# Which engine copies the transposed probabilities out of PSUM: ScalarE and VectorE split by the time in the turn

### What does this kernel compute?

```python
scores = jnp.einsum('bhqd,bhkd->bhqk', q, k) * inv_sqrt_d
scores = scores + attention_mask
scores = jnp.maximum(scores, jnp.finfo(scores.dtype).min)
w = jax.nn.softmax(scores.astype(jnp.float32), axis=-1).astype(q.dtype)
attn_output = jnp.einsum('bhqk,bhkd->bhqd', w, v)
...
a_scores = jnp.einsum('bhqd,bhkd->bhqk', q, a_k) * inv_sqrt_d
a_scores = jnp.tanh(gate) * jax.nn.softmax(a_scores.astype(jnp.float32), axis=-1).astype(q.dtype)
attn_output = attn_output + jnp.einsum('bhqk,bhkd->bhqd', a_scores, a_v)
```

### What does the change do?

Who evacuates a unit no longer depends on its half (units 0 to 7 ScalarE, 8 to 15 VectorE). VectorE now takes units 5 to 12, which fall into slots 8 to 15 of the turn, and ScalarE units 13, 14 and 15 of the batch before and 0 to 4, which fall into slots 0 to 7. Each still does eight a turn. The two semaphores are renamed and their counts follow.

```diff
+            LATE = range(5, 13)
+            def evacuations(b, w):
+                return b * 8 + (w + 1 if w < 5 else w - 4 if w in LATE else w - 7)
...
 # ScalarE
-                        if w < NM:
+                        if w not in LATE:
                             act.wait_ge(s["tr_ready"], b * U + w + 1)
-                            sc.activation(prT[w % 2][:, :, :], trp[:, :], ACT.Copy).then_inc(s["evac_main"], 1)
+                            sc.activation(prT[w % 2][:, :, :], trp[:, :], ACT.Copy).then_inc(s["evac_early"], 1)
...
-                    outputs(B - 1, 11)
+                    for w in (13, 14, 15):
+                        evacuate(B - 1, w)
+                        if w == 13:
+                            outputs(B - 1, 11)
                     outputs(B - 1, 15)
...
 # VectorE
-                        if w >= NM:
+                        if w in LATE:
                             dve.wait_ge(s["tr_ready"], b * U + w + 1)
-                            v.tensor_copy(prT[w % 2][:, :, :], trp[:, :]).then_inc(s["evac_ad"], 1)
+                            v.tensor_copy(prT[w % 2][:, :, :], trp[:, :]).then_inc(s["evac_late"], 1)
...
-                    for w in (13, 14, 15):
-                        evacuate(B - 1, w)
                     outputs(B - 1, 8)
                     outputs(B - 1, 12)
...
 # TensorE
+                    def evacuated(b, w):
+                        pe.wait_ge(s["evac_late" if w in LATE else "evac_early"], evacuations(b, w))
+
                     def transposes(b, w, first=False):
                         pe.wait_ge(s["p_ready"], b * U + w + 1)
                         if w == 0 and not first:
-                            pe.wait_ge(s["evac_ad"], b * NM)
-                        if 1 <= w <= NM:
-                            pe.wait_ge(s["evac_main"], b * NM + w)
-                        if w > NM:
-                            pe.wait_ge(s["evac_ad"], b * NM + w - NM)
+                            evacuated(b - 1, U - 1)
+                        if w > 0:
+                            evacuated(b, w - 1)
...
                     def values(b, p, w, first=False):
-                        if w < NM:
-                            pe.wait_ge(s["evac_main"], b * NM + w + 1)
-                        else:
-                            pe.wait_ge(s["evac_ad"], b * NM + w - NM + 1)
+                        evacuated(b, w)
```

More of the change, by code:

```diff
@@ L821, in build @@
                      "norm_done", "end_done", "att_done", "x_final",
-                     "sc_ready", "nm_ready", "p_ready", "tr_ready", "evac_main", "evac_ad", "pv_done",
+                     "sc_ready", "nm_ready", "p_ready", "tr_ready", "evac_early", "evac_late", "pv_done",
                      "ot_ready", "ot_sb", "ob_ready", "o_taken"]
```

### Where does the old version spend its time?

One profiled execution on the slowest core, in us unless ns is written; L12 is line 12 of the kernel. 1 busy time (PEld: TensorE's weight loads), 2 busy tenths in 40 slices (PEclk: granted clock), 3 DMA queues, 4 the chain that ended last, 5 costly groups with the idle time before them and its releaser, 6 DMA issues. The chain is left out here.

```text
span 1285.7 us, 22276 instructions
## 1 busy us (share of the span) xinstructions
PE 1031.7 (80%) x7224; PEld 619.4 (48%) x7224; DVE 784.8 (61%) x2361; ACT 554.9 (43%) x1728; POOL 349.9 (27%) x493
## 2 busy tenths in 40 slices
PE   4594959575444679999999999999999999998296
PEld 3473838372111335455555555555555555554164
DVE  5777777674222234767777677677767776865322
ACT  3223333321100035755665664565556556665110
POOL 0000000003106155325523532542452352110024
PEclk9686968677666578979988987988988897977589
DMA  7610004106988320000000000000000000000161
GB/s 242 176 54 0 20 0 152 33 21 190 276 209 184 109 99 7 7 2 16 24 14 0 22 14 0 22 14 14 8 14 22 0 14 22 1 18 9 48 163 43
DMA packets 28528, 73.51 MB, mean 57 GB/s; under 512 B 5654, under 2 KB 17722, under 8 KB 24771
## 3 DMA queue, kind: packets, MB, share of 16 engines
q1 hardware_dynamic: 25410, 64.06, 17.5%
q0 software_dynamic: 3072, 8.90, 2.0%
HBM read 56.68 MB, written 16.82 MB: 57 GB/s over the span
## 5 line engine op out<-in xcount | busy, mean ns | idle before, releaser
L1024 ACT ACTIVATE pc<-bank,nm 128x128 f32<-128x128 f32 x1024 | 294.5, 385 | 139.9 <-DVE nm L1230 139.4
L1230 DVE TENSOR_REDUCE nm<-bank 128x4 f32<-128x512 f32 x256 | 175.7, 687 | 89.8 <-PE bank L1401 87.5
L1375 PE MATMUL bank<-idn,pc 128*128 128x128 f32 x1024 | 192.5, 318 | 33.3 <-DVE pcT L1211 26.2
L1375 PEld LDWEIGHTS bank<-idn,pc 128*128 128x128 f32 x1024 | 123.8, 157 | 180.7 <-issue 109.9
L1401 PE MATMUL bank<-kb,qT 32*128 32x512 f32 x512 | 165.3, 725 | 0.7 <-ACT pc L1024 0.7
L1225 DVE TENSOR_TENSOR bank<-bank,mk 128x512 f32<-128x512 f32 x128 | 88.7, 693 | 104.3 <-PE bank L1401 101.4
L125 POOL TENSOR_SCALAR onehot<-iota_t,idx1f 128x128 bf16<-128x128 f32 x256 | 149.2, 600 | 8.8 <-POOLq L954 4.5
L1387 PE MATMUL bank<-pcT,vv 128*32 128x128 f32 x2048 | 121.0, 313 | 0.2 <-DVE pcT L1211 0.2
L1005 ACT ACTIVATE pcT<-bank 128x512 f32<-128x512 f32 x128 | 77.8, 608 | 75.2 <-PE bank L1375 74.8
L896 POOL TENSOR_TENSOR rot<-qk,sinv 128x256 f32<-128x256 f32 x16 | 9.8, 612 | 352.4 <-ACT qk L983 352.4
L1211 DVE COPY pcT<-bank 128x512 f32<-128x512 f32 x128 | 87.8, 686 | 27.0 <-PE bank L1375 23.3
(11 more groups left out here) (230 smaller groups left out, 1608.9 us busy)
## 6 DMA issues: line engine op xcount, KB each, us to landing
wgu<-in_w_gu SPq DMA_DIRECT2D x16, 1408.0 KB, 35.3
wd<-in_w_d SPq DMA_DIRECT2D x16, 704.0 KB
rows<-zrow SPq DMA_DIRECT2D x20, 257.0 KB
rows<-row SPq DMA_DIRECT2D x16, 160.0 KB, 1.8
xe<-rows SPq DMA_DIRECT2D x8, 258.0 KB, 3.8
X<-in_x SPq DMA_DIRECT2D x4, 512.0 KB, 5.2
shared<-in_ctx SPq DMA_DIRECT2D x4, 512.0 KB, 6.2
cT<-in_ctxT SPq DMA_DIRECT2D x16, 128.0 KB, 2.1
```

The costliest lines, as they stand in the source:

```text
L1024: last = sc.activation(pr[u % 4][:, h, :], score[u % 4][:, h * P:(h + 1) * P], ACT.Exp, bias=nm[:, u % 4, h:h + 1])
L1230: v.tensor_reduce(nm[:, u % 4, :], sp4, axis=AX.X, op=ALU.max, negate=True).then_inc(s["nm_ready"], 1)
L1375: last = t.transpose(trp[:, h * P:(h + 1) * P], pr[w % 4][:, h, :], idn[:, :])
```

### What were the times without the change?

| what | value |
|---|---|
| time, median of 3 runs | 1279.44 us (1275.89 to 1299.03) |
| profiled execution | 1287.63 us, its span 1285.7 us |
| granted TensorE clock over the span | 0.814 of full speed |
| busy: TensorE / VectorE / ScalarE / GpSimd | 1031.7 / 784.8 / 554.9 / 349.9 us |
| evacuation by ScalarE (L1005), 128 of them | 0.608 us each |
| evacuation by VectorE (L1211), 128 of them | 0.686 us each |
| mask addition (L1225) and maximum (L1230), VectorE | 0.693 and 0.687 us each |
| the four exponentials of a unit, back to back (L1024) | 1.14 us together |

### What was expected?

The prediction took TensorE to set the attention stage's pace, with stalls and a low clock at each turn's start. From 1279 us it took 22 us of waits and 47 us of clock loss: 1210 us, between 1172 and 1260.

### Faster or slower?

The kernel now needs 5.6% less time.

The changed kernel takes 1213.12 us (median of 10 runs, 1200.81 to 1215.55), the kernel before 1283.34 us (10 runs, 1275.89 to 1299.03). The ratio is 0.9441, 95% interval 0.9401 to 0.9481: about 70 us or 5.6% faster, against a forecast of 1210 us in a range of 1172 to 1260. Executions of one kernel spread: the kernel before took 1260 to 1302 us over 23 executions in three sets, and six of the seven beside the first four experiments were slow ones, more than 1.5% above the fastest.

What follows compares the result with a forecast made beforehand.

Steps and rivals of the forecast that it cites:

- The stall as the trigger of the low clock: Attention stage, turn's start: after each TensorE stall the clock falls to 0.50 for about 10 us, losing 5.1 us.
- 22 of the 34 us of waits go: Turn's first units: TensorE's waits for VectorE's evacuation (24.2 us) and router's rows (9.5 us) shrink by 22 us.
- some tenths: Units 2 to 5: ScalarE becomes the tightest engine, 1.14 + 0.60 us a unit plus hooks, so such short stalls stay.
- The clock's loss goes in most turns, I count 47 us: Attention stage: of 71 us lost to the low clock over 14 turns, 47 us are regained.
- the remaining stalls would still bring the clock down: Attention stage: the low clock persists, only the 22 us of waits are gained, and the kernel takes 1257 us.
- Units 5 to 7 are moved where VectorE has room: VectorE has no mask to add there, and TensorE has 1 to 1.9 us of other products to hide the evacuations.
- ScalarE's queue makes the stalls longer and the kernel slower: Evacuations queue behind exponentials and hooks, TensorE waits 3 us a turn, not 2: 1300 us; slower by over 2%: 0.06.

Runs made afterwards that it cites:

- the first four experiments: Against kernel before: useless products 1232.45 us; only units 5 to 7 moved 1278.23; only 13 to 15 moved 1245.06. Against changed kernel: ScalarE held by two copies 1253.72.

### Why was the prediction right in its sum and wrong in its terms?

**The main cause.** Before, VectorE had to add the mask, take the maximum and evacuate in the first three slots of each turn. It came late, TensorE idled about 2 us out of 3, 1.5 us of it in one piece, and its clock then ran at the lower level (0.50 of 2.4 GHz) for about 10 us, in each of the 13 full turns. With ScalarE, which was idle there, doing those three evacuations, the mean clock over the stage rose from 0.88 to 0.98. TensorE's busy time for the same instructions fell from 668.2 to 601.1 us: 67 of the 71.4 us by which the stage became shorter. The cause is shown from both sides: the old kernel with nothing changed but useless products in its stalls ran its stage at 0.98 and took 1232.45 us, where no execution without them took less than 1260.27; the new kernel with ScalarE held up until TensorE stalled 1.47 us again fell to a mean of 0.91 and took 1253.72 us against 1213.12.

**The stall as the trigger of the low clock: right.** The forecast read it from the fall of the clock behind each stall. It is not a certain trigger: with TensorE stalled 1.47 us once a turn the clock fell in 10 of 13 turns, with 0.72 us in 2 of 13. The Trainium skill, "TensorE: Matmul & The Clock Gate", section "A second HAM failure mode: psum-queue depth-cycling", tells of a kernel whose clock fell and rose because of short idle times between its groups of matmuls; this trace agrees, with idle times of at most 1.5 us for the evacuation.

**"22 of the 34 us of waits go": mis-sized.** TensorE's idle time in the stage went from 40.4 to 36.1 us, 4 us. The waits that were named did go: over the whole stage VectorE's evacuation went from 23.8 to 5.1 us and the router's rows from 7.9 us to nothing. The forecast put "some tenths" on ScalarE becoming the tightest engine. It measured 26.3 us over the stage, above 1.5 us a turn, for its evacuations and its output copies, where it had been 4.9 us. Little of that is the price of the move: with the evacuations left where they were and the clock kept up by useless products, TensorE waited 23.2 us for the same two. Before, TensorE's low clock had hidden that ScalarE could not keep up in these slots.

**"The clock's loss goes in most turns, I count 47 us": mis-sized the other way.** It went in all 13 full turns, and TensorE's busy time fell by 67 us. The forecast feared that the remaining stalls would still bring the clock down. In the changed kernel, where they were 0.5 to 0.7 us in two pieces, they did not; with nearly the same pieces in the kernel that moved only the three evacuations (1204.91 us) they did in 3 of 13 turns. The two errors, 18 us too much and 20 us too little, cancel by luck, so the gain of 69 us that was forecast met 70 us, and the sum of 1210 us met 1213.12 us.

**"Units 5 to 7 are moved where VectorE has room": right, and of no use by itself.** Leaving them on ScalarE, with three one-column copies on VectorE in their place, took 1204.91 us, ratio 0.9429 against 0.9441 for the whole change. Moving only them left the kernel at 1278.23 us, where the kernel before took 1283.34.

**The rival "ScalarE's queue makes the stalls longer and the kernel slower": it did not come.** Its queue did cost 26.3 us, but spread, and the clock stayed up.

### What carries over to other kernels?

When TensorE sets the pace, count a stall twice: its own length, and the time at the low clock behind it. Here stalls of about 2 us a turn cost 5 us a turn of lost clock, and only the second half of that bill was saved. Look at the granted clock in small windows behind each stall before sizing what its removal is worth. And idle time that is broken into pieces can cost far less than the same idle time in one lump: 0.72 and 0.89 us with 5 us between them brought the clock down in 2 of 13 turns, 1.47 us in one piece in 10 of 13. So moving a late task to an engine that becomes the tightest one can still pay.

### What did the runs show of the hardware that was not expected?

- The fall of the clock is a matter of chances that grow with the dose at one instruction: with 0.72 us of idle time there it fell in 2 of 13 turns (stage clock 0.99), with 1.47 us in 10 of 13 (0.91), with 0.5 to 0.7 us and then 1.48 us in 13 of 13 (0.88). The total idle time of the stage was 40.6, 44.1 and 40.4 us. Why the same stall did it in one turn and not in another is not shown.
- Adding TensorE work, 33 us of busy time, made the kernel faster by 51 us against the median of 1283.34 us, as it kept the clock at 2.4 GHz.
- Taking three instructions a turn away from VectorE's program made it sit idle 5.8 us once a pass of its loop. Three one-column copies in their place took that away, and 1245.06 us became 1204.91. The reason stays open; a run with part of an engine's work removed needs this checked before its time is believed.
